# Upper expert one-hots of every fourth unit made on ScalarE instead of VectorE

## The chip, the cores and the metric

The kernel runs on 8 cores of one Trainium2 chip. Each core computes its own eighth of the output; nothing is exchanged between cores. The metric is the device time of the slowest core, in microseconds. The engines of a core are TensorE (PE), VectorE (DVE), ScalarE (ACT), GpSimd (POOL) and SyncE (SP, which issues the DMAs); each works through its own queue of instructions in order, and they wait for each other by semaphores.

## The reference

One gated block over x of 128 batches x 64 tokens x 128 features. First a gated cross-attention, then a layer of 1024 experts:

```
x = x + tanh(g_x) * attention(layernorm(x), ctx)            # 16 heads, every core does all of it
z = layernorm(x)
q = batchnorm(z) @ w_q                                      # statistics over all tokens
sx, sy = top 8 of 32 keys, twice per head (8 heads)         # product keys
scores, pick = top 8 of the 64 sums sx + sy                 # expert number = ix * 32 + iy
o = gelu(z . key_in[expert]) * softmax(scores)
x = x + tanh(g_f) * sum over heads and picks of o * key_out[expert]
```

## The kernel before

The attention runs on every core over all tokens, because the batch statistics need them; the experts are done for the core's own 8 tiles of 128 tokens (`OWN`). The attention ends at about 315 us of the span; the selection of experts follows, up to about 375 us, and then the stage that this change touches.

No expert weights are gathered. GELU of the product of every token with all 1024 experts is computed in advance (`GG`), and the chosen experts' softmax weights are placed on the matching entries by matmuls with one-hots. An expert number is split into an upper part, 0 to 127 (`HI` = 128), and a lower part, 0 to 7 (`LO` = 8). The lists `hi16`, `lo16`, `w1`, `w2` hold, for each of 64 partitions of a tile (8 heads x 8 picks) and each token, the upper and lower number and the weight in two float16 parts. Two tiles make a pair `p` (one on the lower, one on the upper 64 partitions), and a pair is worked in four units of 32 tokens (`Q32`), so there are `UNITS` = 16 units, unit n being quarter `gi = n % 4` of pair `p = n // 4`. For each unit:

- `hi_hots(n)`, VectorE, L1263 to L1270: compares the 32 upper numbers of each partition with a table of 0 to 127 (`iota`); the result of 128 x 4096 float16 goes to slot n % 4 of `A`.
- `place(n)`, TensorE, L1048 to L1061: for each token and half one matmul of the upper one-hot (weights, 64 x 128) with the weighted lower one-hots `Bm` (64 x 16) into PSUM. It waits for `a_ok`, for `b_ok` and for the weighing of the unit three before.
- `second_part(n)`, ScalarE, L835 to L840: copies the second weight part from PSUM to SBUF, scaled.
- `fold(n)`, TensorE: adds that copy to the first part by a matmul with the identity.
- `weigh(n)`, VectorE, L1373 to L1378: multiplies `GG` with the placed weights, in place.

Per pair VectorE also makes the lower one-hots (`lo_ones` L1280, `lo_hots` L1289) and TensorE multiplies the result with the output vectors (`expert_out`, L1077, 32 matmuls in float32), behind which `finish` (VectorE, L1384) adds the residual, and SP stores.

The order on each queue is written out by hand. VectorE: one-hots of units 0, 1 and 2 and the split of the second picks before the loop, then in the loop one-hots of n + 3, weighing of n. TensorE: place n, fold n - 1, and every fourth unit the output matmuls of the pair before. ScalarE has only the second parts in that loop.

The lists come in two groups of picks (each for two pairs). For a group TensorE transposes the picks, ScalarE copies them out (`picks_out`, L783 to L786), VectorE splits the numbers (`split`, L1260 and L1261), POOL computes the rest of the weights (`weight_rest`, L593) and ScalarE writes the lists (`lists_out`, L791 to L794). The second group's `picks_out` and `lists_out` stand on ScalarE's queue directly ahead of `second_part(0)`.

POOL makes the number table `iota` in the attention stage (`number_table`, L556).

Of the kernel before, what the change touches and what calls it, by code (L numbers as in the profile page):

```python
# [7 lines left out]
F16 = mybir.dt.float16  # L8
# [3 lines left out]
ACT = mybir.ActivationFunctionType  # L12
AX = mybir.AxisListType

P = 128
# [13 lines left out]
HI, LO = 128, 8  # L29
# [5 lines left out]
VBUFS = 3  # L35
A_SLOTS = 4
UNITS = 4 * (OWN // 2)
RING = 3


# [6 lines left out]
Q32 = P // 4  # L47
# [24 lines left out]
def wait(eng, sem, value):  # L72

    if value > 0:
        eng.wait_ge(sem, value)
# [33 lines left out]
def gated_block(nc, x, ctx_T, kpos, mask_T, g_x, g_f, wq_T, wk_T, wv_T, wo_T, gamma, beta, w_ffn, keys_T,  # L109
# [10 lines left out]
    with es:  # L120
        def sb(name, shape, dt=F32):
            return es.enter_context(nc.sbuf_tensor(name, shape, dt))[:]

        def sem(name):
            return es.enter_context(nc.semaphore(name))
# [12 lines left out]
        z_stats = sb("z_stats", [P, NG, 6])  # L138
        A = sb("A", [P, A_SLOTS, Q32 // PACK, HI, PACK], F16)
        iota = sb("iota", [P, HI, PACK], F16)  # L140
        planes = sb("planes", [P, NC, G4 * FH, K8], F16)


# [12 lines left out]
        def carver(area, total, start=0):  # L156
            at = [start]

            def carve(shape, dt=F32):
                n = int(np.prod(shape[1:]))  # L160
                words = n if dt in (F32, I32) else (n + 1) // 2
                v = area[0:shape[0], at[0]:at[0] + words]
                at[0] += (words + 7) // 8 * 8
                assert at[0] <= total, at[0]
                if dt != F32:
                    v = v.bitcast(dt)
                if len(shape) > 2:
                    names = "abcde"[:len(shape) - 1]
                    v = v.rearrange(f"p ({' '.join(names)}) -> p {' '.join(names)}",
                                    **{c: shape[1 + q] for q, c in enumerate(names)})  # L170
                return v
            return carve, at
# [4 lines left out]
        carve, _ = carver(AR, WORDS)  # L177
# [44 lines left out]
        carve, at = carver(AR, WORDS)  # L222
        hi16 = carve([P, OWN // 2, P], F16)
# [21 lines left out]
        GG = [carve([P, LO, 2, P]) for _ in range(OWN // 2)]  # L245
        p2 = [carve([P, 2, Q32, LO], F16) for _ in range(2)]
        yb = [carve([P, 2, D]) for _ in range(2)]

        PS = es.enter_context(nc.psum_tensor("PS", [P, 8, 512], F32))[:]

# [24 lines left out]
        picks_ok, picks_T, picks_sb, split_ok, hl_ok, w_ok, rest_ok = (  # L275
            sem(n) for n in ("picks_ok", "picks_T", "picks_sb", "split_ok", "hl_ok", "w_ok", "rest_ok"))
        s8_ok, cand_ok, iota_ok = sem("s8_ok"), sem("cand_ok"), sem("iota_ok")
        picks_hot, planes_last = sem("picks_hot"), sem("planes_last")
        a_ok, b_ok, p_ps, p2_sb, h_ok = (sem(n) for n in ("a_ok", "b_ok", "p_ps", "p2_sb", "h_ok"))
        o_ps, gel_sb, f_ps, y_ok = (sem(n) for n in ("o_ps", "gel_sb", "f_ps", "y_ok"))  # L280
        poolc = sem("poolc")
        oh_ok = sem("oh_ok")
        fold_ps = sem("fold_ps")
        y_out = [sem(f"y_out{n}") for n in range(2)]

        def placed(n, a, part):

            return PS[:, 2 * (n % RING) + a, :].rearrange("p (t c l) -> p c t l", c=2, l=LO)[:, part]

        def placed_both(n, part, order):  # L290

            two = PS[:, 2 * (n % RING):2 * (n % RING) + 2, :]
            return two.rearrange(f"p a (t c l) -> p c {order}", c=2, l=LO)[:, part]

        def of_unit(ap, gi):

            return ap[:, Q32 * gi:Q32 * gi + Q32].rearrange("p (u k) -> p u k", k=PACK)
# [13 lines left out]
        TABLE_PIECES = 1  # L311
# [139 lines left out]
        def _(pool):  # L451
# [4 lines left out]
            for m in (idf, idb, idh):  # L456
                pool.affine_select(out=m, in_=m, compare_op=ALU.not_equal, fill=1.0, base=0,
                                   pattern=[[-1, P]], channel_multiplier=1).then_inc(ids, 1)
# [93 lines left out]
            def number_table(g):  # L552

                if 2 <= g < 2 + TABLE_PIECES:
                    v = slice((g - 2) * HI // TABLE_PIECES, (g - 1) * HI // TABLE_PIECES)
                    pool.iota(iota[:, v], pattern=[[1, HI // TABLE_PIECES], [0, PACK]], base=v.start, channel_multiplier=0,  # L556
                              allow_small_or_imprecise_dtypes=True).then_inc(iota_ok, 1)
                if g in (3 + TABLE_PIECES, 4 + TABLE_PIECES):
                    c = slice(0, NC // 2) if g == 3 + TABLE_PIECES else slice(NC // 2, NC)
                    pool.memset(planes[:, c], 0.0).then_inc(iota_ok, 1)  # L560

            for g in range(NG + 2):
# [17 lines left out]
                if g + 3 < NG:  # L580
                    c_low(g + 3)
                number_table(g)
            pool.wait_ge(iota_ok, TABLE_PIECES + 2)
            pool.wait_ge(bn_var, 1)
            pool.tensor_tensor(bn[:, 4:5], bn[:, 3:4], minus_half, ALU.pow).then_inc(bn_pow, 1)

# [85 lines left out]
        def _(act):  # L672
# [115 lines left out]
            def lists_out(g):  # L788

                wait(act, split_ok, g + 1)  # L790
                act.activation(hi16[:, bass.ds(2 * g, 2), :], codeHL[:, 0], ACT.Copy)  # L791
                act.activation(lo16[:, bass.ds(2 * g, 2), :], codeHL[:, 1], ACT.Copy).then_inc(hl_ok, 1)
                wait(act, rest_ok, g + 1)
                act.activation(w2[:, bass.ds(2 * g, 2), :], wRest, ACT.Copy, scale=W2_SCALE).then_inc(w_ok, 1)  # L794
# [37 lines left out]
            exponentials(OG - 1)  # L832
            lists_out(OG - 2)

            def second_part(n):  # L835

                wait(act, p_ps, n + 1)
                wait(act, fold_ps, n - 1)
                act.activation(p2[n % 2], placed_both(n, 1, "a t l"),  # L839
                               ACT.Copy, scale=1.0 / W2_SCALE).then_inc(p2_sb, 1)  # L840

            picks_out(OG - 1)
            lists_out(OG - 1)
            for n in range(UNITS):
                second_part(n)

        @block.tensor
        def _(pe):
# [199 lines left out]
            def place(n):  # L1048

                p, gi = divmod(n, 4)  # L1050
                wait(pe, a_ok, n + 1)
                wait(pe, b_ok, p + 1)
                wait(pe, h_ok, n - RING + 1)
                for t in range(Q32):
                    u, k = divmod(t, PACK)
                    for a in range(2):
                        r = slice(HALF * a, HALF * a + HALF)
                        last = pe.matmul(PS[:, 2 * (n % RING) + a, 2 * LO * t:2 * LO * t + 2 * LO],  # L1058
                                         A[r, n % A_SLOTS, u, :, k],
                                         Bm[p % 2].rearrange("p u c l k -> p u (c l) k")[r, Q32 // PACK * gi + u, :, k],  # L1060
                                         start=(t == 0), stop=False, skip_group_check=True)  # L1061
                last.then_inc(p_ps, 1)

            def fold(n):

                pe.wait_ge(p2_sb, n + 1)
                for a in range(2):
                    last = pe.matmul(placed(n, a, 0), idh, p2[n % 2][:, a], start=False, stop=True, skip_group_check=True)
                last.then_inc(fold_ps, 1)

            def expert_out(p):

                pe.wait_ge(h_ok, 4 * p + 4)
                wait(pe, y_ok, p)
                for a in range(2):
                    for l in range(LO):
                        last = pe.matmul(PS[:, 6 + a, 0:D], GG[p][:, l, a, :], kout[:, l, :], start=(l == 0), stop=(l == LO - 1))  # L1077
                last.then_inc(f_ps, 1)
# [6 lines left out]
            pe.wait_ge(gel_sb, 4 * (OWN // 2))  # L1085
            for n in range(UNITS):
                place(n)
                if n > 0:
                    fold(n - 1)
                if n % 4 == 2 and n > 4:  # L1090
                    expert_out(n // 4 - 1)
            fold(UNITS - 1)
            expert_out(OWN // 2 - 1)

        @block.vector
        def _(dve):
# [153 lines left out]
            ch.link(dve.tensor_tensor(tmp, scale_c, mean_c, ALU.mult))  # L1250
            dve.tensor_tensor(shift_c, beta_c, tmp, ALU.subtract).then_inc(bn_ok, 1)

            dve.wait_ge(iota_ok, TABLE_PIECES + 2)
            link2 = Chain(dve, dve2)

            def split(g):
# [6 lines left out]
            def hi_hots(n):  # L1263

                p, gi = divmod(n, 4)
                wait(dve, hl_ok, p // 2 + 1)
                wait(dve, p_ps, n - A_SLOTS + 1)
                shape = [P, Q32 // PACK, HI, PACK]
                dve.tensor_tensor(A[:, n % A_SLOTS], of_unit(hi16[:, p], gi).unsqueeze(2).broadcast_to(shape),  # L1269
                                  iota.unsqueeze(1).broadcast_to(shape), ALU.is_equal).then_inc(a_ok, 1)  # L1270
# [117 lines left out]
            lo_ones(0)  # L1388
            hi_hots(0)
            lo_hots(0)  # L1390
            hi_hots(1)
            split(OG - 1)
            hi_hots(2)

            for n in range(UNITS):
                p, gi = divmod(n, 4)
                if n + 3 < UNITS:
                    hi_hots(n + 3)
                weigh(n)
                if gi == 0 and p + 1 < OWN // 2:  # L1400
                    lo_ones(p + 1)
                    lo_hots(p + 1)
                if gi == 3 and p > 0:
                    finish(p - 1)
# [50 lines left out]
```

## Time and profile before

| | |
|---|---|
| time, median of 3 runs | 444.15 us (443.67 to 453.74) |
| the profiled execution | 444.02 us, span of its slowest core 441.9 us |
| spans of the 8 cores | 433.5 to 441.9 us |
| VectorE busy | 378.6 us (86%) |
| TensorE matmuls busy | 350.3 us (79%) |
| ScalarE busy | 262.9 us (59%) |
| POOL busy | 239.3 us (54%) |

The span runs from the first to the last instruction of the slowest core; the time of the execution also has what lies around it. Busy shares are over the whole span and mix stages with different limits. In the page's 40 slices the last seven or so (each 11 us) are the stage of the change: VectorE is at nine tenths or more until the last slice, ScalarE at one tenth, TensorE at three to nine tenths.

### The profile page before, as it was taken

What the parts mean: (1) busy time and instruction counts of PE and PEld (TensorE: products, weight loads), DVE (VectorE), ACT (ScalarE), POOL (GpSimd) and SP (SyncE); (2) the same over time, 40 slices, a digit from 0 to 9 for tenths busy, and PEclk for the clock granted to TensorE, in tenths of its full rate; (3) what the DMA queues carried; (4) which work ended last, traced back from release to release, by engine and by line L of the source; (5) the groups of instructions that cost most, each with busy time, mean ns of one, the idle gap of its engine ahead of it and who ended that gap; (6) DMA issues with size and microseconds to landing.
All of it is one profiled execution on the core that took longest, in us unless ns stands there. A gap on an engine that the chain in (4) does not pass through costs nothing.

```text
span 441.9 us, 15057 instructions; the slowest of 8 cores (433.5 to 441.9 us)
## 1 busy us (share of the span) xinstructions
PE 350.3 (79%) x5684; PEld 287.4 (65%) x5684; DVE 378.6 (86%) x1305; ACT 262.9 (59%) x561; POOL 239.3 (54%) x495
## 2 busy tenths in 40 slices
PE   0468999999999998999999988888694131749885
PEld 0225787787887786787787877778472031639875
DVE  5448899998999999899999989973599999999972
ACT  2147888987888887888988885550474111311110
POOL 5841758887788878778778735425113654100000
PEclk9999999998899999999999999996699565657669
DMA  6546743854754764753553435400000000000000
GB/s 166 134 126 184 197 147 73 203 139 95 180 128 86 182 151 86 180 145 104 138 130 97 115 110 118 165 3 1 1 1 1 1 1 1 1 4 1 15 15 25
DMA packets 54487, 40.33 MB, mean 91 GB/s; under 512 B 7440, under 2 KB 46352, under 8 KB 54416
## 3 DMA queue, kind: packets, MB, share of 16 engines
q1 hardware_dynamic: 54416, 39.38, 35.4%
q8 instruction: 46, 0.75, 0.8%
q14 instruction: 25, 0.20, 0.2%
HBM read 29.92 MB, written 9.18 MB: 88 GB/s over the span
## 4 chain that ended last, share of the span: by engine, by line
PE 38%; DVE 30%; ACT 17%; issue 10%; POOL 2%; DMA 2%; SPq 0%; ACTq 0%; DVEq 0%; POOLq 0%
PE PS L918 8%; PE PS L930 8%; ACT AR L766 5%; DVE A L1269 5%; PE PS L942 4%; PE PS L862 4%; DVE AR L1339 4%; ACT AR L709 4%; ACT AR L761 4%; DVE AR L1189 3%; DVE AR L1212 3%; PE PS L902 2%; PE PS L870 2%; DVE AR L1326 2%; PE PS L1077 2%
## 5 line engine op out<-in xcount | busy, mean ns | idle before, releaser
L761 ACT ACTIVATE AR<-PS 128x512 f32<-128x512 f32 x128 | 69.6, 595 | 42.8 <-PE PS L918 42.3
L1212 DVE TENSOR_REDUCE AR<-PS 128x16 f32<-128x1024 f32 x64 | 77.7, 1214 | 9.8 <-PE PS L908 9.7
L1189 DVE TENSOR_TENSOR AR<-PS,AR 128x512 f32<-128x512 f32 x128 | 82.5, 686 | 2.2
L930 PE MATMUL PS<-AR 128*64 128x18 f32 x2048 | 72.3, 213 | 13.9 <-ACT AR L761 6.6
L930 PEld LDWEIGHTS PS<-AR 128*64 128x64 f32 x2048 | 66.7, 139 | 18.9 <-ACT AR L761 11.3
L766 ACT ACTIVATE AR<-AR 128x512 f32<-128x512 f32 x128 | 73.6, 631 | 0.0
L918 PE MATMUL PS<-idf,AR 128*128 128x128 f32 x512 | 68.4, 278 | 0.7 <-issue 0.7
L918 PEld LDWEIGHTS PS<-idf,AR 128*128 128x128 f32 x512 | 59.6, 144 | 1.0 <-issue 0.8
L508 POOL TENSOR_SCALAR AR<-X,ln_mean,ln_rstd 128x128 f32<-128x128 f32 x114 | 49.9, 449 | 1.7
L1269 DVE TENSOR_TENSOR A<-AR,iota 128x4096 f16<-128x4096 f16 x16 | 36.9, 2309 | 0.0
L839 ACT ACTIVATE AR<-PS 128x512 f16<-128x512 f32 x16 | 9.4, 595 | 41.0 <-PE PS L1058 41.0
L942 PE MATMUL PS<-AR 128*128 128x128 f32 x128 | 31.9, 332 | 2.2 <-DVE X L1205 0.7
L908 PEld LDWEIGHTS PS<-AR 64*128 64x128 f16 x1024 | 27.9, 113 | 6.9 <-issue 0.5
L535 POOL TENSOR_SCALAR AR<-AR 128x512 bf16<-128x512 int32 x16 | 31.2, 1953 | 1.4
L491 POOL TENSOR_TENSOR ln_pow<-ln_var,minus_half 128x8 f32<-128x8 f32 (+1 forms) x19 | 27.9, 1467 | 1.5
L908 PE MATMUL PS<-AR 64*128 64x64 f16 x1024 | 28.6, 195 | 0.0
L902 PE MATMUL PS<-idb,AR 64*128 64x512 bf16 x128 | 26.9, 398 | 1.7 <-DMA AR<-q_d 1.3
L1058 PEld LDWEIGHTS PS<-AR,A 64*128 64x128 f16 x1024 | 18.6, 114 | 14.8 <-DVE A L1269 12.4
L1058 PE MATMUL PS<-AR,A 64*128 64x16 f16 x1024 | 19.8, 176 | 10.3 <-DVE AR L1378 9.2
L1027 PE MATMUL PS<-idh,planes 128*128 128x128 f16 x80 | 8.1, 295 | 24.4 <-POOL planes L636 13.3
L870 PE MATMUL PS<-A 128*128 128x512 f16 x48 | 14.5, 416 | 15.0 <-DVE A L1161 12.0
L529 POOL TENSOR_TENSOR A<-AR,A 128x512 f16<-128x512 f32 x13 | 15.1, 1164 | 19.7 <-ACT AR L683 19.7
(132 smaller groups left out, 748.9 us busy)
## 6 DMA issues: line engine op xcount, KB each, us to landing
AR<-k_d SPq DMA_DIRECT2D x96, 64.0 KB, 3.1
AR<-q_d SPq DMA_DIRECT2D x96, 64.0 KB, 4.2
X<-in_x SPq DMA_DIRECT2D x8, 512.0 KB, 9.2
AR<-in_ctx_T SPq DMA_DIRECT2D x16, 256.0 KB, 5.6
AR<-in_mask_T SPq DMA_DIRECT2D x8, 512.0 KB, 6.8
k_d<-AR SPq DMA_DIRECT2D x16, 256.0 KB, 2.9
q_d<-AR SPq DMA_DIRECT2D x16, 256.0 KB, 3.6
AR<-kpos_d SPq DMA_DIRECT2D x16, 128.0 KB, 5.2
```

The lines of the kernel that those rows point to most:

```text
L508: pool.tensor_scalar(dst[:, t, :], X[:, G4 * g + t, :], ln_mean[:, n % 2, i:i + 1], ln_rstd[:, n % 2, i:i + 1], ALU.add, ALU.mult).then_in ...
L761: act.activation(e_sb[:, 512 * n:512 * n + 512], PS[:, 5 + n, :], ACT.Copy).then_inc(e_T_sb, 1)
L766: act.activation(e[:, 512 * n:512 * n + 512], e[:, 512 * n:512 * n + 512], ACT.Exp, scale=1.0 / SCORE).then_inc(probs, 1)
L902: pe.matmul(PS[:, 3 + n, :].rearrange("p (h k) -> p h k", k=S), mb[par][r, t], idb[r, r].unsqueeze(1).broadcast_to([64, HG, S]), start=Tru ...
L908: last = pe.matmul(PS[:, 3 + n, S * h:S * h + S], Qp[par][r, h].rearrange("p c s t -> p (c s) t")[:, :, t], Kp[par][r, h, t], start=False, ...
L918: last = pe.transpose(PS[:, 5 + n, c * P:c * P + P], E[i % 2][:, 2 * p:2 * p + 2, :].rearrange("p h k -> p (h k)"), idf)
L930: last = pe.matmul(PS[64 * c:64 * c + 64, 7, 18 * p:18 * p + 18], ET[i % 2][:, p, 64 * c:64 * c + 64], Vt[g % VBUFS][:, t, c, p], start=Tr ...
L942: pe.matmul(wo_place(i), aT, WoT, start=True, stop=True).then_inc(wo_ok, 1)
L1058: last = pe.matmul(PS[:, 2 * (n % RING) + a, 2 * LO * t:2 * LO * t + 2 * LO], A[r, n % A_SLOTS, u, :, k], Bm[p % 2].rearrange("p u c l k - ...
L1189: dve.tensor_tensor(E[i % 2][:, hs, :], PS[:, 3 + n, :].rearrange("p (h k) -> p h k", k=S), rows(smax[:, hs], S), ALU.subtract).then_inc(s ...
L1212: dve.tensor_reduce(smax, PS[:, 3:5, :].rearrange("p b (h k) -> p (b h) k", k=S), AX.X, ALU.max).then_inc(max_ok, 1)
L1269: dve.tensor_tensor(A[:, n % A_SLOTS], of_unit(hi16[:, p], gi).unsqueeze(2).broadcast_to(shape), iota.unsqueeze(1).broadcast_to(shape), AL ...
```

## The change

Units 1, 5, 9 and 13 (`ACT_UNITS`) get their upper one-hots from ScalarE: with the upper number negated as a bias, it computes |v - number| for the 128 table values v, one instruction for each of the 32 tokens, and then relu(1 - distance), which is 1 where they are equal and 0 elsewhere, in 4 pieces (`CHUNKS`) of 8 tokens. These units' slot of `A` is laid out token by token. The work for unit 1 stands on ScalarE's queue ahead of the second group's `picks_out`; the work for unit 5, 9 and 13 stands in pieces behind the four second parts of the group before. VectorE's instructions for these units go, and its split of the second picks now stands behind the one-hots of units 0 and 2. `place` waits for the fourth piece (`a_act`) in place of `a_ok`. POOL makes a table of 128 numbers and a constant 1.

```diff
+ACT_UNITS = tuple(range(1, UNITS, 4))
+CHUNKS = 4
...
+        numbers = sb("numbers", [P, HI], F16)
+        one = sb("one", [P, 1])
...
+        neg = carve([P, Q32])
+        dist = carve([P, Q32, HI], F16)
...
+        def token_major(n):
+
+            return A[:, n % A_SLOTS].rearrange("p u v t -> p (u v t)").rearrange("p (k v) -> p k v", v=HI)
+
+        def dve_units(n):
+
+            return n + 1 - sum(u <= n for u in ACT_UNITS)
...
+                if g == 2 + TABLE_PIECES:
+                    pool.iota(numbers, pattern=[[1, HI]], base=0, channel_multiplier=0,
+                              allow_small_or_imprecise_dtypes=True).then_inc(iota_ok, 1)
+                    pool.memset(one, 1.0).then_inc(iota_ok, 1)
...
             exponentials(OG - 1)
             lists_out(OG - 2)
 
+            def negated(m):
+
+                n = ACT_UNITS[m]
+                p, gi = divmod(n, 4)
+                act.wait_ge(hl_ok, p // 2 + 1)
+                wait(act, dist_ok, CHUNKS * m)
+                act.activation(neg, hi16[:, p, Q32 * gi:Q32 * gi + Q32], ACT.Copy, scale=-1.0).then_inc(neg_ok, 1)
+
+            def distances(m, q):
+
+                act.wait_ge(neg_ok, m + 1)
+                wait(act, a_act, CHUNKS * m)
+                for t in range(Q32 // CHUNKS * q, Q32 // CHUNKS * (q + 1)):
+                    last = act.activation(dist[:, t], numbers, ACT.Abs, bias=neg[:, t:t + 1])
+                last.then_inc(dist_ok, 1)
+
+            def act_hots(m, q):
+
+                n = ACT_UNITS[m]
+                some = slice(Q32 // CHUNKS * q, Q32 // CHUNKS * (q + 1))
+                act.wait_ge(dist_ok, CHUNKS * m + q + 1)
+                wait(act, p_ps, n - A_SLOTS + 1)
+                act.activation(token_major(n)[:, some], dist[:, some], ACT.Relu, bias=one, scale=-1.0).then_inc(a_act, 1)
+
+            act.wait_ge(iota_ok, TABLE_PIECES + 4)
+            negated(0)
+            distances(0, 0)
+            distances(0, 1)
+            act_hots(0, 0)
+            distances(0, 2)
+            act_hots(0, 1)
+            distances(0, 3)
+            act_hots(0, 2)
+            act_hots(0, 3)
...
             picks_out(OG - 1)
             lists_out(OG - 1)
             for n in range(UNITS):
                 second_part(n)
+                m, j = (n + 4) // 4, n % 4
+                if m < len(ACT_UNITS):
+                    if j == 0:
+                        negated(m)
+                        distances(m, 0)
+                        distances(m, 1)
+                    if j == 1:
+                        act_hots(m, 0)
+                        distances(m, 2)
+                        act_hots(m, 1)
+                    if j == 2:
+                        distances(m, 3)
+                        act_hots(m, 2)
+                    if j == 3:
+                        act_hots(m, 3)
...
             def place(n):
 
-                wait(pe, a_ok, n + 1)
+                if n in ACT_UNITS:
+                    pe.wait_ge(a_act, CHUNKS * (ACT_UNITS.index(n) + 1))
+                else:
+                    pe.wait_ge(a_ok, dve_units(n))
...
-                                         A[r, n % A_SLOTS, u, :, k],
+                                         token_major(n)[r, t] if n in ACT_UNITS else A[r, n % A_SLOTS, u, :, k],
...
             hi_hots(0)
             lo_hots(0)
-            hi_hots(1)
+            hi_hots(2)
             split(OG - 1)
-            hi_hots(2)
 
             for n in range(UNITS):
                 p, gi = divmod(n, 4)
-                if n + 3 < UNITS:
+                if n + 3 < UNITS and n + 3 not in ACT_UNITS:
                     hi_hots(n + 3)
```

## Rows read from the trace of the kernel before

**Rows 1.** Chain of waits, 375 to 442 us, its shares by line.

```profile
by line: DVE A L1269 33.1%; issue 19.9%; PE PS L1077 14.1%; DVE AR L1378 11.4%; DVE AR L1289 5.1%; DVE AR L1280 3.7%; PE PS L1058 3.6%; DVE AR L1384 2.0%; PE PS L1068 1.4%; DVE AR L1260 0.9%; ACT AR L839 0.9%; DVEq L75 0.3%; DVE AR L1261 0.
```

**Rows 2.** Windows of two pairs: busy us (count) by engine, clock, DMA.

```profile
387.20:400.30 13.10, 7.95 (x269) 6.49 (x270) 13.06 (x12) 2.39 (x4) 0.00 (x0) 0.50 0.02 4
400.30:413.80 13.50, 12.03 (x300) 11.05 (x299) 13.46 (x14) 2.39 (x4) 0.00 (x0) 0.75 0.04 12
```

**Rows 3.** Waits from 372 us on: total us, times, longest.

```profile
ACT AR L839 <- PE PS L1058: 41.0, 14, 6.8
```

**Rows 4.** Timeline of VectorE: start us, duration us, engine, line.

```profile
381.37 0.70 DVE L1260 TENSOR_SCALAR AR<-AR 128x256 uint16<-128x256 uint16 x1
...
389.05 2.28 DVE L1269 TENSOR_TENSOR A<-AR,iota 128x4096 f16<-128x4096 f16 x1
391.25 0.68 DVE L1378 TENSOR_TENSOR AR<-AR,PS 128x512 f32<-128x512 f32 x1
```

**Rows 5.** Timeline of ScalarE, 370 to 421 us.

```profile
370.05 0.40 ACT L791 ACTIVATE AR<-AR 128x256 f16<-128x256 uint16 x1
370.36 0.40 ACT L792 ACTIVATE AR<-AR 128x256 f16<-128x256 uint16 x1
370.66 0.40 ACT L794 ACTIVATE AR<-AR 128x256 f16<-128x256 f32 x1
379.27 0.38 ACT L783 ACTIVATE AR<-PS 128x256 uint16<-128x256 f32 x1 [8.21 <-PE PS L1032]
...
379.82 0.40 ACT L786 ACTIVATE AR<-PS 128x256 f32<-128x256 f32 x1
382.24 0.42 ACT L791 ACTIVATE AR<-AR 128x256 f16<-128x256 uint16 x1 [2.02 <-DVE AR L1261]
...
383.17 1.06 ACT L839 ACTIVATE AR<-PS 128x512 f16<-128x512 f32 x2
...
420.88 0.60 ACT L839 ACTIVATE AR<-PS 128x512 f16<-128x512 f32 x1 [0.89 <-PE PS L1058]
```

**Rows 6.** Lines of ScalarE by shape, whole span: busy us, mean ns, idle before.

```profile
L683 ACT ACTIVATE AR<-AR 128x512 f32<-128x512 f32 x16 | 9.8, 615 | 0.0
...
L799 ACT ACTIVATE AR<-ZT,bn 128x128 f32<-128x128 f32 x8 | 3.8, 484 | 3.7 <-DVE bn L1251 3.7
...
L806 ACT ACT_TABLE_LOAD x1 | 1.3, 1283 | 0.0
...
L794 ACT ACTIVATE AR<-AR 128x256 f16<-128x256 f32 x2 | 0.8, 400 | 0.0
```

**Rows 7.** Timeline of ScalarE, short instructions and their successors.

```profile
121.57 0.28 ACT L722 ACTIVATE AR<-PS 128x128 f32<-128x128 f32 x1
121.72 0.61 ACT L687 ACTIVATE AR<-PS 128x512 f16<-128x512 f32 x1
...
325.78 0.48 ACT L799 ACTIVATE AR<-ZT,bn 128x128 f32<-128x128 f32 x1
326.17 0.58 ACT L820 ACTIVATE AR<-PS 128x512 f32<-128x512 f32 x1
```

**Rows 8.** Timeline of TensorE, from 421 us on.

```profile
421.53 1.23 PE L1058 MATMUL PS<-AR,A 64*128 64x16 f16 x64 [0.37 <-DVE AR L1378]
...
425.50 0.61 PE L1068 MATMUL PS<-AR,idh 128*128 128x256 f16 x2
425.90 5.86 PE L1077 MATMUL PS<-kout,AR 128*128 128x128 f32 x32
...
435.28 3.81 PE L1077 MATMUL PS<-kout,AR 128*128 128x128 f32 x32 [1.27 <-DVE AR L1384]
```

**Rows 9.** Timeline of POOL.

```profile
83.32 1.20 POOL L556 IOTA iota<- 128x512 f16 x1
...
98.50 1.16 POOL L529 TENSOR_TENSOR A<-AR,A 128x512 f16<-128x512 f32 x1 [1.65 <-ACT AR L683]
...
380.35 1.62 POOL L593 TENSOR_TENSOR AR<-AR 128x256 f32<-128x256 f32 x1 [4.46 <-ACT AR L786]
```

More of the change, by code:

```diff
@@ L282, in gated_block @@
         oh_ok = sem("oh_ok")
+        neg_ok, dist_ok, a_act = sem("neg_ok"), sem("dist_ok"), sem("a_act")
         fold_ps = sem("fold_ps")
@@ L582, in _ @@
                 number_table(g)
-            pool.wait_ge(iota_ok, TABLE_PIECES + 2)
+            pool.wait_ge(iota_ok, TABLE_PIECES + 4)
             pool.wait_ge(bn_var, 1)
@@ L1251, in _ @@
             dve.tensor_tensor(shift_c, beta_c, tmp, ALU.subtract).then_inc(bn_ok, 1)
-            dve.wait_ge(iota_ok, TABLE_PIECES + 2)
+            dve.wait_ge(iota_ok, TABLE_PIECES + 4)
             link2 = Chain(dve, dve2)
```

## The prediction

> **What bounds the kernel now.** I read the cores first: the profiled core is one of the two slowest and both dies are alike, so its trace stands for the run. The page then shows VectorE busiest overall, but that is a mean over stages; only what follows 371 us is touched. There the chain of waits runs through VectorE: line 1269, which makes the upper one-hots, is its largest part at 33.1% [rows 1]. The windows, cut where VectorE begins a new pair of tiles, show it busy 13.06 of 13.10 us and 13.46 of 13.50 us, and ScalarE only 2.39 us in each [rows 2]. The waits from 372 us on show where the idle time lies: ScalarE's second part waits 41.0 us in all for the placing matmuls [rows 3]. So in the tail a group of four units lasts 13.1 to 13.5 us, set by VectorE; after the last unit the end is TensorE's: the output matmuls from 425.90 us to the end of the span at 441.9 us, 16.0 us later [rows 8].
>
> **What it removes.** Four of the sixteen one-hot instructions, units 1, 5, 9 and 13. One lasts 2.28 us and the next instruction follows 2.2 us after it starts (389.05 to 391.25) [rows 4]. So VectorE's group falls from 13.5 to about 11.2 us. If nothing else set the pace, the gain would be 4 x 2.2 = 8.8 us at the most.
>
> **What it adds on ScalarE, and its price.** Per unit: one negation of 128x32, 32 absolute differences of 128x128 with a bias read from memory, 4 relus of 128x1024 with a bias from memory. No row shows these forms, so I work with the distance from start to start, since instructions of ScalarE overlap: copies of 128x256 last 0.40 us but follow each other every 0.30 to 0.31 us [rows 5, 6].
> - Absolute difference. From 256 to 512 columns a copy in SBUF grows from 400 to 615 ns, 0.84 ns a column [rows 6]; 128 columns fewer than the 0.305 us copy makes 0.198 us. The one instruction with 128x128 that takes scale and bias from memory (line 799) starts at 325.78 us and the next at 326.17 us: 0.39 us [rows 7]. So two operands cost 0.19 us, one 0.095, and I take **0.293 us**, halfway, because the new instruction has one of the two. The ends: 0.15 us below (a 128x128 copy from PSUM without such operands, 121.57 to 121.72 us) and 0.39 us above (line 799 as it is) [rows 7]. 32 x 0.293 = 9.38 us.
> - Relu. 615 ns plus 512 x 0.84 ns is 1.045 us; the operand adds 0.095, the overlap takes 0.095 off again: 1.045 us, 4 x = 4.18 us. Without the operand's price it would be 0.95, with two 1.14: 0.4 us a unit either way.
> - Negation. 400 ns less 224 x 0.84 ns is 0.21 us, and the first difference waits for it, say 0.07 us (estimate, the gap of two dependent steps): 0.28 us.
> - One unit: 0.28 + 9.38 + 4.18 = **13.84 us** of ScalarE, for 2.2 us of VectorE. With four second parts (two lasted 1.06 us together, so 0.47 each [rows 5]) a group needs 15.75 us of ScalarE, against 11.2 of VectorE. **ScalarE becomes the pace.**
>
> The Trainium skill, "ScalarE: Activation LUTs", section "What ACT_TABLE_LOAD costs", prices an instruction with one pointer operand at about 280 ns plus 0.833 ns a column, 93 ns more for a second one, and lets neighbours overlap by 93 ns: 294 ns and 1.04 us here, by which the sum would stay at 457 us. For two operands it gives 480 ns, and line 799 shows 484 [rows 6].
>
> Table loads I cost at nothing: plain copies at 379 us run after the exponential's table without one [rows 5]; the bound is one load, 1.28 us [rows 6]. The same page, section "Table sets: the hidden batching unit", says that relu and abs are in every set, so no load; no row here shows it.
>
> **The start.** The first unit's work is queued on ScalarE behind the copies that end at 370.97 us and in front of the second picks' copies, which ran from 379.27 to 380.22 us [rows 5]. 370.97 + 13.84 = 384.8. Then the three picks copies, to 385.75 us. VectorE by then stands at the split (line 1260), with the rest of its queue behind it (the one-hots of unit 3, the weighing of unit 0). The split takes 0.87 us (381.37 to 382.24), and POOL's remainder of the weights 1.62 us (380.35 to 381.97) [rows 4, 5, 9]; the last list copy waits for that, so the second part of unit 0 starts at about 387.7 us instead of 383.17. Place of unit 1 is free at 384.9 us and hides in this.
>
> **The groups.** The queue then runs second part 0, negation, differences, second part 1 and so on. Each second part finds its unit placed: VectorE has 4.5 us to spare in a group, placing takes 1.23 us and folding 0.6 [rows 8]. The tightest place is unit 7 (and 11): its placing stands behind the 32 output matmuls on TensorE's queue, 5.86 us at the slow clock [rows 8]; from second part 5 that makes 0.5 + 0.6 + 5.86 + 1.23 = 8.2 us, while ScalarE comes back to second part 7 after 0.5 + 4.4 + 0.5 + 3.4 = 8.8 us. It just fits. Three groups: 3 x 15.75 = 47.25, so second part 12 starts at 434.95 us instead of 420.88 [rows 5].
>
> **The end.** The one-hots of unit 13 are complete then. Place 13, fold 12, place 14, fold 13: twice 1.23 + 0.6 makes 3.7 us, which VectorE's one-hots of 14 and 15 no longer hold up; the output matmuls of pair 2 start at 438.8 us, and with the 16.0 us of before [rows 8] the span ends at 454.8 us. The profiled execution took 444.02 us for a span of 441.9, so 2.1 us lie around it: **456.9 us**. It stands 0.13 us below the median shown (444.15), so the forecast is 2.9% slower.
>
> Small edits. POOL makes a second number table and a constant in the attention stage; the present table of four times the columns takes 1.20 us [rows 9], so at most that, and in the round before the new instructions it waits 1.65 us for ScalarE [rows 9]: nothing, 1.2 us if that slack were gone. The placing of these units reads its weights contiguously instead of by strides of four: gain or loss is hidden, since TensorE waits (0.2 us a unit either way).
>
> **Rivals.**
> - Not slower: *the memory operand is free*. All 128 differences hang on it, so 0.01 us of distance is 1.28 us of time. At 0.198 us the time is 456.9 - 12.2 = 444.7 us; at 0.15 VectorE's 11.2 us set the pace, second part 0 starts near 383.2 and 12 at 416.7, which ends at 438.7 us. It decides from 0.26 us on (within 2%) and breaks even at 0.19. For it: no row has one such operand alone. Against: line 799 is dearer by more than columns explain.
> - *One operand costs all that line 799 shows*: 0.39 us, 128 x 0.097 = 12.4 us more, 469 us. Against: line 799 has two.
> - *TensorE sets the pace as well*: in a slower round the granted clock, 0.50 of full (1.2 GHz) in one window and 0.75 in the next [rows 2], stays at the low level. The last output matmuls would take 5.9 instead of 3.8 us, and units 7 and 11 come 1 us late each: 461 us. For it: no row shows what the clock does in a slower round. Against: the work behind second part 12 is that of before in the same order.
>
> **How the numbers follow.** Forecast 0.75, free operand 0.13, dear operand 0.06, TensorE 0.06. The forecast's own range is 452 to 462 us: 0.28 to 0.31 us a difference are 1.7 and 2.2 us, the relus 1.6 either way (16 x 0.1), the start and the clock 2. For 8 in 10 the range goes to 445, where the nearer free-operand case lies, and to 463. Two per cent, 435.3 and 453.0 us, is about what a measurement of this kernel tells from no change. Slower: 0.70 of the forecast's 0.75 and both dear cases, 0.82; within: the forecast's other 0.05 and 0.11 of the free operand, 0.16; faster needs less than 0.15 us a difference and cheaper relus besides: 0.02.
>
> **What would show it.** Right: ScalarE busy nearly without a gap from 371 us to about 435; second parts four apart 15 to 16.5 us; differences starting every 0.29 us; VectorE idle before the split until about 385.8 us and idle in the groups, waiting for folds. Wrong: ScalarE still waiting for placing matmuls (operand free, VectorE bound), or TensorE busy when ScalarE waits (third rival), or a table load among the differences.

## The result, and the profile after

The changed kernel takes 457.49 us (median of four runs, 455.68 to 457.55) against 444.4 us for the kernel before (median of four). Over the runs outside a slower state that the chip shows now and then, the ratio is 1.029, with a 95% interval from 1.0256 to 1.0325: slower. The profiled execution took 457.55 us, and its slowest core spans 455.7 us. Ratios below stand against the kernel before run on the same chip; its median was 446.5, 446.3 and 445.0 us in the three sets, so ratios and traces say more there than plain times.

The page of the kernel after, its first lines and the lines of ScalarE's differences and VectorE's one-hots:

```profile
span 455.7 us, 15228 instructions; the slowest of 8 cores (445.8 to 455.7 us)
## 1 busy us (share of the span) xinstructions
PE 346.3 (76%) x5684; PEld 284.8 (62%) x5684; DVE 370.5 (81%) x1301; ACT 316.5 (69%) x709; POOL 238.5 (52%) x497
...
L867 ACT ACTIVATE AR<-numbers,AR 128x128 f16<-128x128 f16 x128 | 38.6, 388 | 0.1
...
L1341 DVE TENSOR_TENSOR A<-AR,iota 128x4096 f16<-128x4096 f16 x12 | 27.8, 2318 | 0.0
```

VectorE lost four of sixteen instructions and some 8 us of work, ScalarE gained 54 us. Where the time went is seen in the windows of the kernel after, cut at the second parts of units 0, 4, 8 and 12 (columns as in [rows 2]: busy us and count of PE, PEld, DVE, ACT and POOL, then clock and DMA):

```profile
371.40:387.90 16.50, 7.11 (x170) 6.58 (x170) 12.26 (x28) 15.54 (x44) 1.61 (x2) 0.60 0.01 2
387.90:403.60 15.70, 5.93 (x200) 3.95 (x200) 9.85 (x10) 15.67 (x42) 0.00 (x0) 0.50 0.01 2
403.60:419.30 15.70, 11.69 (x296) 10.40 (x296) 10.15 (x10) 15.67 (x43) 0.00 (x0) 0.68 0.01 4
419.30:435.00 15.70, 12.08 (x296) 11.00 (x296) 10.73 (x12) 15.67 (x43) 0.00 (x0) 0.67 0.04 10
435.00:455.70 20.70, 15.13 (x264) 13.88 (x264) 7.97 (x10) 2.35 (x5) 0.00 (x0) 0.81 0.08 21
```

In [rows 2] VectorE filled its 13.1 and 13.5 us and ScalarE 2.39 of them. Now ScalarE fills 15.67 of 15.70 us three times over, and VectorE about 10. The timeline of ScalarE shows the pieces (start, duration; a merged line counts to the end of its last instruction):

```profile
371.41 0.21 ACT L860 ACTIVATE AR<-AR 128x32 f32<-128x32 f16 x1
371.66 4.78 ACT L867 ACTIVATE AR<-numbers,AR 128x128 f16<-128x128 f16 x16
376.34 1.13 ACT L876 ACTIVATE A<-AR,one 128x1024 f16<-128x1024 f16 x1
377.38 2.43 ACT L867 ACTIVATE AR<-numbers,AR 128x128 f16<-128x128 f16 x8
...
385.17 0.36 ACT L802 ACTIVATE AR<-PS 128x256 uint16<-128x256 f32 x1
...
386.99 0.42 ACT L810 ACTIVATE AR<-AR 128x256 f16<-128x256 uint16 x1 [0.93 <-DVE AR L1333]
...
387.93 0.57 ACT L893 ACTIVATE AR<-PS 128x512 f16<-128x512 f32 x1
...
403.60 0.58 ACT L893 ACTIVATE AR<-PS 128x512 f16<-128x512 f32 x1
...
419.29 0.58 ACT L893 ACTIVATE AR<-PS 128x512 f16<-128x512 f32 x1
...
434.98 0.58 ACT L893 ACTIVATE AR<-PS 128x512 f16<-128x512 f32 x1
```

Sixteen differences start within 376.34 - 371.66 = 4.68 us, 0.2925 us each; a relu takes 377.38 - 376.34 = 1.04 us of the queue; unit 1 takes 385.17 - 371.41 = 13.76 us. The second parts that [rows 5] have at 383.17 and 420.88 us (units 0 and 12) start at 387.93 and 434.98. The other side of it, in VectorE's timeline (first line: the split) and in the waits from 372 us on:

```profile
386.10 0.23 DVE L1332 TENSOR_SCALAR AR<-AR 128x256 uint16<-128x256 uint16 x1 [4.20 <-ACT AR L805]
```

```profile
DVE AR L1450 <- PE PS L1140: 20.6, 6, 5.5
...
ACT AR L893 <- PE PS L1130: 8.1, 3, 5.8
```

VectorE now stands idle 4.20 us before the split and 20.6 us before weighings. ScalarE's wait for placing, 41.0 us in [rows 3], is down to 8.1, all of it behind second part 12.

### The profile page after: what moved, and what is told of

It is laid out like the page before. It is cut to its first block, busy times and chain, and to the rows that moved or that the text cites. A ratio compares the mean times of both kernels' runs of the same rounds, so it can differ in the third digit from the quotient of the medians.

```text
span 455.7 us, 15228 instructions; the slowest of 8 cores (445.8 to 455.7 us)
## 1 busy us (share of the span) xinstructions
PE 346.3 (76%) x5684; PEld 284.8 (62%) x5684; DVE 370.5 (81%) x1301; ACT 316.5 (69%) x709; POOL 238.5 (52%) x497
## 4 chain that ended last, share of the span: by engine, by line
PE 37%; ACT 26%; DVE 20%; issue 10%; DMA 4%; POOL 2%; SPq 1%; ACTq 0%; DVEq 0%; POOLq 0%
PE PS L987 7%; PE PS L999 7%; ACT AR L867 6%; ACT AR L785 5%; PE PS L1149 5%; PE PS L1011 4%; ACT AR L728 4%; DVE AR L1411 4%; ACT AR L780 4%; PE PS L931 3%; DVE AR L1261 3%; DVE AR L1284 3%; DVE AR L1398 2%; PE PS L971 2%; PE PS L939 2%
## 5 line engine op out<-in xcount | busy, mean ns | idle before, releaser
L987 PEld LDWEIGHTS PS<-idf,AR 128*128 128x128 f32 x512 | 58.6, 143 | 1.7 <-issue 1.6
L867 ACT ACTIVATE AR<-numbers,AR 128x128 f16<-128x128 f16 x128 | 38.6, 388 | 0.1
L1341 DVE TENSOR_TENSOR A<-AR,iota 128x4096 f16<-128x4096 f16 x12 | 27.8, 2318 | 0.0
L1450 DVE TENSOR_TENSOR AR<-AR,PS 128x512 f32<-128x512 f32 x16 | 10.9, 685 | 20.7 <-PE PS L1140 20.6
L971 PEld LDWEIGHTS PS<-idb,AR 64*128 64x128 bf16 x128 | 6.6, 93 | 32.0 <-issue 23.6
L728 ACT ACTIVATE AR<-PS 64x256 f32<-64x256 f32 x64 | 25.3, 395 | 0.6
L706 ACT ACTIVATE AR<-PS 128x512 f16<-128x512 f32 x32 | 19.4, 605 | 7.8 <-PE PS L939 4.2
```

The lines of the kernel that those rows point to most:

```text
L728: last = act.activation(Vt[g % VBUFS][64 * h2:64 * h2 + 64, :, c, :, (HD + 1) * h2:(HD + 1) * h2 + HD], src[:, :, :, h2, :], ACT.Copy, sca ...
L867: last = act.activation(dist[:, t], numbers, ACT.Abs, bias=neg[:, t:t + 1])
L971: pe.matmul(PS[:, 3 + n, :].rearrange("p (h k) -> p h k", k=S), mb[par][r, t], idb[r, r].unsqueeze(1).broadcast_to([64, HG, S]), start=Tru ...
L987: last = pe.transpose(PS[:, 5 + n, c * P:c * P + P], E[i % 2][:, 2 * p:2 * p + 2, :].rearrange("p h k -> p (h k)"), idf)
```

## The experiments

The theory is that ScalarE's queue sets the pace: the distance of its instructions times their number, in front of the second parts. Rivals are that placing merely waits for late one-hots, that the start is the loss, or that the short instructions are priced otherwise.

**The memory operand.** The differences become plain copies; the subtraction and the absolute value are left out.

```diff
-                    last = act.activation(dist[:, t], numbers, ACT.Abs, bias=neg[:, t:t + 1])
+                    last = act.activation(dist[:, t], numbers, ACT.Copy)
```

> The 128 short instructions are plain scaled copies without the bias from memory; the subtraction and the absolute value are left out, all else is as changed. Pace theory (ScalarE's issue distance sets the group): the distance falls from the 0.293 us of the changed kernel to about 0.20 us, a group of four second parts from 15.68 to 12.7 us, the time by 128 x 0.095 = 12.2 us to about 445 us. Late one-hot theory (the price is the new wait of placing for ScalarE's one-hots and not the length of ScalarE's queue): the same direction but only unit by unit where placing waits, 6.7 us in all by the waits of the changed kernel, so not below 450 us. If the operand costs nothing: 457 us.

It measured 447.25 us, ratio 1.0033 (0.9998 to 1.0068). Lines by shape and the second parts 0, 4, 7 and 8 in ScalarE's timeline:

```profile
L867 ACT ACTIVATE AR<-numbers 128x128 f16<-128x128 f16 x128 | 26.8, 295 | 0.1
```

```profile
386.74 0.57 ACT L893 ACTIVATE AR<-PS 128x512 f16<-128x512 f32 x1
...
399.46 0.58 ACT L893 ACTIVATE AR<-PS 128x512 f16<-128x512 f32 x1
...
411.87 0.60 ACT L893 ACTIVATE AR<-PS 128x512 f16<-128x512 f32 x1 [1.12 <-PE PS L1130]
...
413.40 0.60 ACT L893 ACTIVATE AR<-PS 128x512 f16<-128x512 f32 x1
```

One lasts 295 ns instead of 388, 93 ns less (0.095 us was taken). This run takes away the bias from memory and the absolute value at once; the last experiment tells the two apart. There an absolute value without a bias from memory lasts 1045 ns on 1024 columns and a relu with one 1138 ns, so the 93 ns are the operand's and not the function's. The first group takes 12.72 us, as expected; the second 13.94, because unit 7, behind the output matmuls, is now later than ScalarE by 1.12 us. The late one-hot theory, which allowed no less than 450 us, falls. Without the operand the change would be no gain either.

**The price of columns.** The same instructions on 64 of the 128 columns; the relu reads them twice.

```diff
-                    last = act.activation(dist[:, t], numbers, ACT.Abs, ...)
+                    last = act.activation(dist[:, t, 0:HI // 2], numbers[:, 0:HI // 2], ACT.Abs, ...)
```

> The 128 short instructions work on 64 columns instead of 128; the relu reads those twice, so its size stays (upper numbers from 64 up come out wrong). What part of the 0.293 us goes with columns? If 0.84 ns a column, the distance falls by 0.054 us to 0.24 us, the time by 6.9 us to about 450.6 us, a group to 13.95 us. If the price were all in columns: 0.147 us, VectorE paces, about 439 us. If it were all fixed: 457 us.

It measured 450.98 us, ratio 1.0102 (1.0057 to 1.0147). The line by shape:

```profile
L867 ACT ACTIVATE AR<-numbers,AR 128x64 f16<-128x64 f16 x128 | 31.7, 335 | 0.1
```

388 - 335 = 53 ns for 64 columns, 0.83 ns a column. At that price 128 columns are 0.107 of the 0.2925 us distance; the other 0.19 us are paid 128 times.

**The start.** Units 5, 9 and 13 alone on ScalarE.

```diff
-ACT_UNITS = tuple(range(1, UNITS, 4))
+ACT_UNITS = tuple(range(5, UNITS, 4))
...
-            hi_hots(2)
+            hi_hots(1)
             split(OG - 1)
+            hi_hots(2)
```

> ScalarE makes the one-hots of units 5, 9 and 13 alone; VectorE makes those of unit 1 again and the second picks' copies stand where they did. Pace theory: second part 0 starts where it did before the change (4.5 us earlier than in the changed kernel against the list copies), the three groups keep 15.7 us each: 457.5 - 4.5 = 453 us. If the start were the larger part of the loss: near 444 us. If the start is hidden behind the groups: 457 us.

It measured 452.44 us, ratio 1.0156 (1.0096 to 1.0216). Second parts 0, 4 and 8 start at 382.18, 397.86 and 413.56 us: the groups keep their 15.7 us. Second part 0 now comes 12.2 us behind the list copies instead of 16.5. Both parts of the loss are there: the start with about 4.3 us in the trace, the groups with the rest.

**VectorE's work back.** VectorE makes all sixteen one-hots, placing waits for those alone, and ScalarE does the new work into a tile that nobody reads.

```diff
-                if n in ACT_UNITS:
-                    pe.wait_ge(a_act, CHUNKS * (ACT_UNITS.index(n) + 1))
-                else:
-                    pe.wait_ge(a_ok, dve_units(n))
+                wait(pe, a_ok, n + 1)
...
-                act.activation(token_major(n)[:, some], dist[:, some], ...)
+                act.activation(spare[:, some], dist[:, some], ...)
...
-                if n + 3 < UNITS and n + 3 not in ACT_UNITS:
+                if n + 3 < UNITS:
```

> VectorE makes all sixteen one-hots in the old order and placing waits for those alone; ScalarE still does the whole new work, into a tile that nobody reads. Pace theory: VectorE's 8.8 us were worth nothing in the changed kernel and the wait for ScalarE's one-hots is not what holds, the second parts behind ScalarE's queue are: group 15.7 us, 456 to 458 us. Late one-hot theory: nothing waits for ScalarE's one-hots any more, so the time falls to 445 to 450 us.

It measured 458.02 us, ratio 1.0254 (1.0197 to 1.0311). The first two groups in windows, and who waits for the second parts:

```profile
388.20:403.90 15.70, 6.30 (x222) 4.34 (x224) 14.07 (x12) 15.67 (x43) 0.00 (x0) 0.50 0.01 2
403.90:419.60 15.70, 11.89 (x320) 10.66 (x317) 12.52 (x11) 15.67 (x43) 0.00 (x0) 0.69 0.02 4
```

```profile
PE PS L1138 <- ACT AR L894: 21.8, 8, 5.4
```

No one-hot of ScalarE is waited for and the groups last 15.70 us all the same: folds wait 21.8 us for second parts. VectorE is given back all that it was relieved of, and the ratio's interval overlaps that of the changed kernel (1.0256 to 1.0325). This settles it against the late one-hots.

**A part of the unit.** If the pace is the longer of two queues, the unit should be divided. ScalarE makes 20 tokens of every fourth unit from the second group on, VectorE the other 12.

```diff
-ACT_UNITS = tuple(range(1, UNITS, 4))
+ACT_UNITS = tuple(range(5, UNITS, 4))
+PIECES = (slice(0, 8), slice(8, 16), slice(16, 20))
...
+ON_ACT = 20
...
+                u0 = ON_ACT // PACK if n in ACT_UNITS else 0
+                shape = [P, Q32 // PACK - u0, HI, PACK]
+                dve.tensor_tensor(A[:, n % A_SLOTS, u0:], of_unit(hi16[:, p], gi)[:, u0:]...
```

> ScalarE makes 20 of the 32 tokens of units 5, 9 and 13 (three pieces of 8, 8 and 4), VectorE the other 12 and all other units. ScalarE's group: 0.28 + 20 x 0.293 + 2 x 1.045 + 0.62 + 4 x 0.47 = 10.7 us. VectorE's: 13.5 - 2.2 + 0.85 = 12.1 us, so VectorE paces again. Pace theory: up to 3 x 1.35 = 4 us less than the kernel before, 440 us; about 0.5 us a group of that may go to the wait of the weighing behind the output matmuls, so 440 to 442 us. Rival (any ScalarE work between second parts delays fold and weighing): 445 us or more.

A second version starts `ACT_UNITS` at 6 instead of 5.

> As the one with part of units 5, 9 and 13, but for units 6, 10 and 14. In the trace before, the one-hots of units 6, 10 and 14 stand right ahead of a weighing that the next output matmuls need, and those of 14 on the path to the last but one output matmuls. Pace theory: 440 us, not more than the version with units 5, 9 and 13, and up to 1.5 us less if the wait behind the output matmuls holds there.

With units 5, 9 and 13 it measured 441.76 us, ratio 0.9936 (0.9895 to 0.9977); with units 6, 10 and 14, 441.53 us, ratio 0.9900 (0.9862 to 0.9938). Both intervals lie below 1, so both are faster than the kernel before, but by less than the 2% that the prediction names as what such a measurement tells; they overlap, so which units are divided makes no difference that is shown. The windows of the second, cut where VectorE begins a pair:

```profile
385.60:397.40 11.80, 8.05 (x271) 6.12 (x270) 11.77 (x12) 11.77 (x33) 0.00 (x0) 0.50 0.01 3
397.40:409.60 12.20, 11.40 (x294) 10.37 (x294) 12.16 (x13) 10.25 (x27) 0.00 (x0) 0.78 0.05 14
```

The windows that were 13.1 and 13.5 us long in [rows 2] are 11.8 and 12.2, and VectorE is without a gap again.

Two variations of it:

```diff
-ACT_UNITS = tuple(range(6, UNITS, 4))
+ACT_UNITS = (1,) + tuple(range(6, UNITS, 4))
+PARTS = {1: 16, 6: 20, 10: 20, 14: 20}
```

> As the version with 20 tokens of units 6, 10 and 14 on ScalarE, and besides 16 tokens of unit 1 ahead of the second picks' copies: 0.28 + 16 x 0.293 + 2 x 1.045 = 7.1 us, which fits into the 8.2 us that ScalarE waits there in the trace before, so the picks are not held. VectorE saves another 1.1 us ahead of its split. Pace theory: 1 us less than with units 6, 10 and 14 alone, about 1.2% under the kernel before. Rival (whatever ScalarE does ahead of the picks holds the start): not faster than without it, or up to 1 us slower.

It measured 441.16 us, ratio 0.9908 (0.9871 to 0.9944). The second part of unit 0 starts 11.1 us after the list copies instead of 12.2, as meant, but the intervals do not tell this version from the one without.

```diff
-PIECES = (slice(0, 8), slice(8, 16), slice(16, 20))
-ON_ACT = 20
+PIECES = (slice(0, 8), slice(8, 16), slice(16, 24))
+ON_ACT = 24
```

> 24 instead of 20 tokens of units 6, 10 and 14. ScalarE's group: 0.28 + 24 x 0.293 + 3 x 1.045 + 4 x 0.47 = 12.3 us; VectorE's 11.85 us. Pace theory: ScalarE just becomes the longer one, a group of about 12.3 us as against 12.1, so within 1 us of the version with 20 tokens and not faster than it. Rival (VectorE's work alone counts): 0.25 us a group less, 0.7 us faster.

It measured 442.74 us, ratio 0.9950 (0.9914 to 0.9986). Second parts 0 and 4 start at 383.02 and 395.34 us, 12.32 us apart as ScalarE's sum says. It was not faster, as expected, but the interval overlaps those with 20 tokens.

**POOL for the differences.** Eight large instructions of ScalarE a unit instead of 37, behind four of the idle POOL.

```diff
+                    pool.tensor_tensor(dist[m % 2][:, k * q:k * q + k], numbers.unsqueeze(1).broadcast_to(shape),
+                                       hi16[:, p, some].unsqueeze(2).broadcast_to(shape), ALU.subtract)...
...
+                act.activation(dist[m % 2][:, some], dist[m % 2][:, some], ACT.Abs).then_inc(dist_ok, 1)
```

> For units 6, 10 and 14 POOL, which is idle in this stage, makes the differences of a piece of 8 tokens in one instruction (128x1024), and ScalarE then the absolute values and relus in pieces of the same size: 8 instructions a unit instead of 37, 4 x 0.95 + 4 x 1.045 = 8 us; with four second parts 9.9 us a group, against VectorE's 11.2. Pace theory without a contention of POOL and VectorE: 3 x 2.2 = 6.6 us less than before, about 438 us. Rival: POOL and VectorE slow each other, as the split of 0.70 us beside a POOL instruction against 0.21 us in the trace before; with some 8 us of POOL a unit, 24 us in all, VectorE's losses eat the gain: 442 to 450 us.

It measured 456.96 us, ratio 1.0234 (1.0166 to 1.0303): the rival, and by more than it said. POOL's differences by shape; then lines of VectorE and ScalarE by shape while POOL works (386.5 to 419.4 us):

```profile
L697 POOL TENSOR_TENSOR AR<-numbers,AR 128x1024 f16<-128x1024 f16 x12 | 34.8, 2932 | 0.0
```

```profile
L1331 DVE TENSOR_TENSOR A<-AR,iota 128x4096 f16<-128x4096 f16 x5 | 18.0, 3622 | 0.0
L1351 DVE TENSOR_TENSOR AR<-AR 128x1024 f16<-128x1024 f16 x4 | 9.1, 2321 | 0.1
L868 ACT ACTIVATE AR<-AR 128x1024 f16<-128x1024 f16 x8 | 8.2, 1045 | 0.7 <-POOL AR L697 0.7
L876 ACT ACTIVATE A<-AR,one 128x1024 f16<-128x1024 f16 x7 | 8.0, 1138 | 2.4 <-PE PS L1120 2.4
...
L1342 DVE TENSOR_TENSOR AR<-AR,iota 128x1024 f16<-128x1024 f16 x2 | 3.6, 1778 | 0.0
L1440 DVE TENSOR_TENSOR AR<-AR,PS 128x512 f32<-128x512 f32 x5 | 3.3, 673 | 0.0
L1323 DVE TENSOR_SCALAR AR<-AR 128x256 uint16<-128x256 uint16 x1 | 1.9, 1931 | 0.0
```

Beside POOL an upper one-hot of VectorE takes 3.62 us in the mean instead of 2.28 and the lower one-hots 1.78 and 2.32 instead of 0.68 and 0.69, while the weighing, which has one input in PSUM, keeps its 0.67 us; from 419.86 us on, behind POOL's last, the upper one-hots are back at 2.28. One half of the split, with a single input in SBUF, took 1.93 us beside POOL's first difference; it took 0.22 us in the kernel before. Summed over these lines VectorE lost about 17 us, against the 6.6 us that it was relieved of; the difference is about the 10.7 us by which the run is longer than the kernel before on its chip. The Trainium skill, "SBUF — State Buffer", section "Who interferes with whom", says that a VectorE instruction with two inputs in SBUF contends with a POOL instruction that reads SBUF, and that one with at most one such input does not if it runs outside the 2-port performance modes: the trace agrees in the one-hots and in the weighing. The split was slowed with one input; whether it ran in such a mode no trace here shows.

## Why the prediction was right, point by point

- *The price on ScalarE.* A difference every 0.293 us was said, 0.2925 measured; the relu 1.045 and 1.04; a unit 13.84 and 13.76; a group 15.75 and 15.67 to 15.69. Halving line 799's extra price was the choice that decided, and the run without the operand shows 93 ns for one. One sum is slightly off: 13.84 and four times 0.47 make 15.72, not 15.75. Here the Trainium skill ("ScalarE: Activation LUTs", section "What ACT_TABLE_LOAD costs") agrees with the trace: its 280 ns plus 0.833 ns a column make 387 ns, and the rows have 388. No table load stands among the differences in the timeline. The section "Table sets: the hidden batching unit" of that page of the Trainium skill says that relu and abs are in every set, and the trace agrees for the set in use.
- *The start.* Second part 0 was put 16.7 us behind the list copies and came 16.5 us behind (371.41 to 387.93), with VectorE idle before the split until 386.10 us.
- *The tightest place.* Unit 7 is placed at 416.73 us and its second part starts at 417.77, without a wait; unit 11 has 433.08 against 433.46. It just fits, and in the run without the operand, at a pace 3 us quicker, it no longer does.
- *The end: the step that missed.* The 16.0 us from the last but one output matmuls were carried over, with 5.86 us for those and 3.81 for the last. The slowest core now has

```profile
438.75 4.86 PE L1149 MATMUL PS<-kout,AR 128*128 128x128 f32 x32
...
447.12 5.44 PE L1149 MATMUL PS<-kout,AR 128*128 128x128 f32 x32 [1.27 <-DVE AR L1456]
```

  and 16.95 us to the end of the span, against 16.0 in [rows 8]. The last 32 ran at a granted clock of 0.69, where the core before had 1.00; those ahead of them were 1.00 us quicker than before and made up for a part. The third rival was right in this half: that the work before them is the same did not keep the last matmuls at their clock. Its other half, units 7 and 11 late, did not come.
- *The stretch ahead of the end: a wrong step and a right sum.* VectorE's one-hots of unit 14 were said to hold up nothing. They do: the weighing of unit 11 stands behind them on VectorE's queue, and placing 14 waits 0.65 us for it.

```profile
434.05 2.28 DVE L1341 TENSOR_TENSOR A<-AR,iota 128x4096 f16<-128x4096 f16 x1
436.25 0.68 DVE L1450 TENSOR_TENSOR AR<-AR,PS 128x512 f32<-128x512 f32 x1
```

```profile
435.14 0.96 PE L1130 MATMUL PS<-AR,A 64*128 64x16 f16 x64 [0.24 <-ACT A L876]
...
437.08 1.34 PE L1130 MATMUL PS<-AR,A 64*128 64x16 f16 x64 [0.65 <-DVE AR L1450]
```

  From second part 12 to the output matmuls it took 3.77 us all the same, where the prediction has 3.85 (its own 3.7 would make 438.65, not 438.8): placing 13 took 0.96 us instead of 1.23 and fold 12 0.39 instead of 0.6. That is luck.
- *The sum.* The list copies of this core end 0.44 us later than those of the core before, the start and groups are 0.4 us shorter, the stretch ahead of the end 0.1 us shorter and the end 0.95 us longer, which gives a span of 455.7 us instead of 454.8. That the time came out within 0.6 us rests in part on these differences cancelling; that ScalarE sets the pace, at the prices named, does not.
- *POOL's small additions* were costed at nothing. They took 0.25 and 0.10 us at 104.5 us of the span, right behind an instruction before which POOL had waited 3.08 us for ScalarE. No run took them out alone, so that they cost nothing is argued only.

## What to carry to other kernels

Before moving work to an engine that looks idle, multiply the number of instructions by their distance on that engine and add what already stands in its queue in that stage; compare with what the other engine has left, group by group. Here 13.8 us of ScalarE were given for 2.2 us of VectorE in a round of 13.5. When the work comes out larger than the slack, move only a part that leaves both queues shorter than the one that set the pace. Which units are divided, and 20 tokens or 24, could not be told apart here.

## What the runs showed of the hardware that was not expected

In these two kernels the last 32 output matmuls come in two lengths, 3.81 and 5.44 us, for the same instructions: 5.44 on one of the eight cores before (core 6) and on four after (cores 0, 1, 4 and 5). The granted clock goes with it: 0.69 in each of these five stretches, which is partly at 1.2 and partly at 2.4 GHz, and 1.00, which is 2.4 GHz throughout, in the eleven of 3.81 us. On the five cores the 32 output matmuls just before ran at a higher clock than on the others (0.73 to 0.78 against 0.60 to 0.66) and took 4.75 to 5.05 us instead of 5.5 to 6.0. So the two partly cancel: from the last but one output matmuls to the end of the span these cores take 16.9 to 17.1 us, the others 15.8 to 16.3. The nine other runs have the same order on all their cores: 5.05 us or less for the 32 before is followed by 5.38 us or more for the last, 5.08 us or more by 3.81 (twice 4.53). No edit here was made to control it; why a core gets one order or the other stays open.

Placing a unit whose one-hots lie token by token, so that the matmuls read their weights contiguously, took 0.96 to 1.02 us in the changed kernel, against 1.23 to 1.34 for the other twelve units. In the run with VectorE's work back, which places from VectorE's layout, the same four units take 1.23 to 1.24 us. The prediction allowed 0.2 us a unit either way and called it hidden. Who writes the tile differs between the two runs as well as its layout, so the layout alone is not separated.

POOL's subtraction of 128x1024 float16, expected at 2 us, took 2.93 beside VectorE, and VectorE's instructions with both inputs in SBUF 1.6 to 3.4 times their usual time. Three units with POOL's help cost 2.3% of the time, three units on ScalarE alone 1.6%; the two intervals overlap.
